# Issuing the second chunk's token load ahead of the other weights

**Profiler page.** The page is one execution under the profiler, slowest core; times in us unless marked ns, Lnnn a source line. Parts: engine busy times, 40 slices in busy tenths (PEclk is TensorE's granted clock), DMA queues, the critical chain, the costliest instruction groups (busy, mean ns, idle before and its releaser), DMA issues.

```text
span 452.2 us, 4949 instructions
## 1 busy us (share of the span) xinstructions
PE 371.7 (82%) x1326; PEld 194.4 (43%) x1326; DVE 339.4 (75%) x680; ACT 357.2 (79%) x579; POOL 160.0 (35%) x151
## 2 busy tenths in 40 slices
PE   0197177569945959899999999999999999999992
PEld 0164032334312325445545445555455554565540
DVE  4178999999999999846979769689899577562211
ACT  2196999879967688779987797999887977878573
POOL 2014553353135764401434703564127017053100
PEclk9997566899985798899999999999999999999997
DMA  6410000000000000000100001001000100011002
GB/s 209 159 47 24 10 14 23 1 1 23 1 1 0 0 2 0 1 0 1 23 2 1 0 0 25 1 1 23 0 2 0 25 1 0 0 25 24 2 0 46
DMA packets 10352, 8.16 MB, mean 18 GB/s; under 512 B 828, under 2 KB 9812, under 8 KB 10196
## 3 DMA queue, kind: packets, MB, share of 16 engines
q1 hardware_dynamic: 10324, 7.84, 6.4%
HBM read 5.74 MB, written 2.10 MB: 17 GB/s over the span
## 4 chain that ended last, share of the span: by engine, by line
PE 46%; DVE 20%; ACT 16%; issue 9%; POOL 3%; DMA 3%; SPq 2%; DVEq 0%; ACTq 0%; POOLq 0%
PE p L1405 9%; PE p L1390 7%; ACT L462 5%; PE p L1328 3%; PE p L1233 3%; PE p L1336 3%; DMA xtok<-x 3%; PE p L1225 3%; PE p L1317 2%; PE p L1392 2%; PE p L1311 2%; PE p L1358 2%; DVE prod L1102 2%; DVE kk L1033 2%; POOL prod L425 2%
## 5 line engine op out<-in xcount | busy, mean ns | idle before, releaser
L462 ACT ACT_TABLE_LOAD x67 | 86.0, 1283 | 1.9 <-PEq L1598 0.7
L425 POOL TENSOR_TENSOR prod<-prod 128x512 f32<-128x512 f32 (+1 forms) x48 | 71.2, 1500 | 45.2 <-DVE prod L1102 43.8
L1390 PE MATMUL p<-h,w 128*128 128x512 f32 x192 | 68.5, 482 | 0.2 <-ACT attn L688 0.2
L1405 PE MATMUL p<-he,wt 128*128 128x512 f32 x128 | 61.4, 597 | 0.0
L712 ACT ACTIVATE he<-p,be_c 128x512 f32<-128x512 f32 x64 | 42.6, 688 | 11.6 <-PE p L1392 7.6
L1102 DVE TENSOR_TENSOR prod<-p,kv 128x512 f32<-128x512 f32 x64 | 40.1, 683 | 7.4 <-PE p L1358 7.2
L1390 PEld LDWEIGHTS p<-h,w 128*128 128x128 f32 x192 | 35.9, 191 | 18.0 <-issue 12.6
L1311 PE MATMUL p<-xg,wcm 128*128 128x512 f32 x96 | 32.0, 462 | 12.5 <-DVE pr L1094 4.6
L1061 DVE TENSOR_TENSOR prod<-p,kv 128x1024 f32<-128x1024 f32 x32 | 37.3, 1218 | 3.7 <-ACT kv L665 3.6
L429 POOL TENSOR_TENSOR h<-h,h 128x512 fp32r<-128x512 f32 x8 | 10.2, 1273 | 78.4 <-ACT h L693 78.4
L1317 PE MATMUL p<-kk,wt 128*128 128x512 f32 x64 | 32.0, 609 | 5.6 <-DVE kk L1033 5.6
(11 more groups left out here) (207 smaller groups left out, 833.9 us busy)
## 6 DMA issues: line engine op xcount, KB each, us to landing
xtok<-x SPq DMA_DIRECT2D x14, 128.0 KB, 2.9
out<-otok SPq DMA_DIRECT2D x14, 128.0 KB
prod<-setup_only SPq DMA_DIRECT2D x1, 1536.0 KB, 8.1
wt<-weights SPq DMA_DIRECT2D x1, 576.0 KB, 8.2
wt<-weights SPq DMA_DIRECT2D x1, 256.0 KB, 3.5
pen<-penalty_rows SPq DMA_DIRECT2D x1, 256.0 KB, 10.4
xtok<-x SPq DMA_DIRECT2D x2, 126.0 KB
out<-otok SPq DMA_DIRECT2D x2, 126.0 KB
```

What stands on the lines that cost most here:

```text
L425: g.tensor_tensor(a, a, b, ALU.add).then_inc(s_add, 1)
L462: a.preload_act_table_set(functions)
L1390: t.matmul(ps("pre", 8 * j + e)[:, :], w1[:, wp, e * C:e * C + C], h2[j % 2][:, hp, :], start=(wp + hp == 0), stop=False)
L1405: t.matmul(ps("moe", j)[:, :], wt[:, W_2 + e * C:W_2 + e * C + C], he[:, (8 * j + e) % 3, :], start=False, stop=(e == E - 1)).then_inc(s_m ...
```

**Timings so far.**

| what | value |
|---|---|
| time, median of 3 runs (lowest to highest) | 453.23 us (452.73 to 455.48) |
| the profiled execution: its time, its span | 454.02 us, 452.2 us |
| busy: TensorE, ScalarE, VectorE, GpSimd | 82%, 79%, 75%, 35% of the span |
| granted TensorE clock, mean of the span | 0.926 |
| setup load of 1536 KB, from issue to landing | 8.1 us |
| last setup load (`pen`, 256 KB), issued at 8.00 us, to landing | 10.4 us |
| VectorE busy from 100 to 200 us | 94.62 us |
| TensorE busy from 300 to 400 us | 99.43 us |

**Computes.**

```python
x = x + _L0_attn_ref(_layernorm(x), ...)     # RWKV: LN, W_tm, recurrence over t, then LN, W_cm, relu^2, W_cp
x = x + _L0_ffn_ref(_layernorm(x), ...)      # attention over the 8 sequences at one t, LN, router, 8 experts, LN

# RWKV, time mixing
kvr = _layernorm(x, g1, b1) @ W_tm
k, v, r = jnp.split(kvr, 3, axis=-1)
k = k * tmk + x_prev * (1.0 - tmk)
...
y, new_state = _wkv(time_decay, time_first, k, v)   # scan over the tokens, carries (aa, bb)
x = x + r * y
# channel mixing
kk = xn @ W_cm
...
x = x + rr * (jnp.square(jax.nn.relu(kk)) @ W_cp)
```

**Change tried.** SyncE issues the two transfers of chunk 1's tokens (128 KB each) directly behind the four loads on `s_load_tm`, ahead of the eight loads on `s_load_rest`. All transfers, their sizes, their semaphores and the lists of the other engines are as they were.

```diff
             sp.dma_start(vec[:, :], vectors).then_inc(s_load_tm, 16)
             sp.dma_start(boot[:, U_ROWS:U_CMK], setup_only[:, U_ROWS:U_CMK]).then_inc(s_load_tm, 16)
             sp.dma_start(wt[:, 0:W_CP], weights[:, 0:W_CP]).then_inc(s_load_tm, 16)
+            load_x(1)
             sp.dma_start(cst[:, K_CENTRE:K_ALL], consts[:, K_CENTRE:K_ALL]).then_inc(s_load_rest, 16)
             sp.dma_start(boot[:, U_CMK:U_ZERO], setup_only[:, U_CMK:U_ZERO]).then_inc(s_load_rest, 16)
             sp.dma_start(wt[:, W_CP:W_QKV], weights[:, W_CP:W_QKV]).then_inc(s_load_rest, 16)
...
             sp.dma_start(b2e[:, :], b2_experts).then_inc(s_load_rest, 16)
             sp.dma_start(pen[:, :], penalty_rows).then_inc(s_load_rest, 16)
 
-            load_x(1); load_x(2); load_x(3); load_x(4); load_x(5); load_x(6); load_x(7); store(0); store(1)
+            load_x(2); load_x(3); load_x(4); load_x(5); load_x(6); load_x(7); store(0); store(1)
             store(2); store(3); store(4); store(5); store(6); store(7)
```

**Effect.** The kernel now needs 1.3% less time.

| | before | after |
|---|---|---|
| time, median (lowest to highest), 4 runs each | 453.4 us (452.73 to 455.48) | 447.74 us (446.17 to 448.13) |
| the profiled execution: its time, its span | 454.02 us, 452.2 us | 448.11 us, 446.3 us |
| granted TensorE clock, mean of the span | 0.926 | 0.918 |
| setup load of 1536 KB, issue to landing | 8.1 us | 7.8 us |
| last setup load (`pen`), issued, to landing | 8.00 us, 10.4 us | 9.57 us, 10.2 us |

The ratio of after to before is 0.9871, with a 95% interval of 0.9846 to 0.9897: the change makes the kernel 1.3% faster, 5.7 us by the medians. The spans of the two profiled executions differ by 5.9 us.

The account below looks back on a forecast made before the run. The prediction took one DMA queue to bound the kernel where the change acts, with chunk 1's tokens behind the setup loads. Its sum was 453.2 - 7.2 (chunk 2 landing earlier) + 0.5 (small losses) = 446.5 us, range 442 to 451.5.

Parts of the forecast that it names:

- Chunk 1 was to land at 9 to 10 us: Start of the kernel: chunk 1's tokens, issued at about 4.6 to 5.8 us, let its transposes start some 9.5 us earlier.
- a saving of 7.2 us: VectorE's wait for chunk 2: its load lands at 19.5 to 20 us instead of 26.95; 26.95 minus 19.7.
- Small losses of 0.5 us: Flat deduction from the saving, 0.5 us, with no place in the kernel named.
- The saving was to travel to the end: After the start: VectorE busy 94.62 of 100 us from 100 to 200 us, TensorE full behind it, hardly a swallowing wait.
- The other side: TensorE's slow-clock part stretched by the earlier start: 10 us more at half speed, about 456 us; slower by over 1% 0.04.

**Why the prediction was right.**

The main cause of the gain: in the kernel before, the load of chunk 1's tokens stood in SyncE's one queue behind 3 MB of setup data that nobody needed yet, landed at 19.1 us, and left all compute engines idle from 10.5 to 19.1 us. With the load ahead of them the tokens land at 8.9 us. How much of this arrives is set by the next load of the same kind, that of chunk 2: VectorE's statistics of it start at 20.50 us instead of 26.98, 6.48 us earlier, and the kernel ends 5.7 us earlier (453.4 to 447.74 us, 446.5 predicted). With a third buffer and chunk 2's load early too, they start at 16.44 us and the kernel takes 443.8 us; with chunk 1's load put behind the 1536 KB load they start at 24.73 us and it takes 451.35 us.

Point by point:

- Chunk 1 was to land at 9 to 10 us and its transposes to start some 9.5 us earlier. It landed at 8.93 us, and they started 10.13 us earlier. Right, and slightly better.
- Chunk 2's load was to go out near 14 us, meet a full queue and land at 19.5 to 20 us, behind setup data that are through at about 19 us, for a saving of 7.2 us. It went out at 13.17 us and landed at 20.47 us, so the term was mis-sized: 6.48 us in the profiled execution. The last setup load landed at 19.8 us there. In a second execution of the same kernel it landed at 18.4 us and the statistics started at 19.13 us, a saving of 7.85 us; chunk 2 came 0.7 us behind the setup data both times, and the forecast lies between the two. The Trainium skill, "DMA: Bandwidth & Descriptors", section "Queues, rings and completion order", says that each DMA engine consumes the descriptors of a ring in order. The trace agrees: issued into the full queue chunk 2 took 6.66 us, and 3.12 us when it was issued at 21.6 us into an empty one.
- Small losses of 0.5 us were taken off without a mechanism, so that this term is near the measured one is luck. One loss has a name now: 0.62 us where TensorE's clock falls to half among 16 small matmuls, so that short operations of VectorE start behind a product of GpSimd and end only with it (0.93 us instead of 0.27 for the first).
- The saving was to travel to the end, as VectorE and then TensorE are nearly full. Right: 5.86 us at the keys of chunk 1 (38 us), 5.5 us at the first output, 5.9 us at the end.
- The other side was more time at half clock: 10 us more of it was to eat the gain and leave about 456 us. The first half-clock part moved and did not grow. A microsecond with a mean clock of 0.78 was at half clock for 0.44 us, and worked out so at both of its ends the part lasted from 40.3 to 64.2 us before and from 31.6 to 55.5 us after, 23.9 us both times. But of the later parts one was longer (20.5 us before, 23.9 after, both between 123 and 153 us), and there was one more of 3.4 us. Over the first 200 us the rows of one microsecond add up to 61.5 us at half clock before and 68.3 us after. So 6.8 of the 10 us came, and the gain was not eaten: from the keys of chunk 1 to the end both kernels took 408.2 us. The price was too high in any case, as 10 us at half clock hold 5 us of work at full clock and cannot cost TensorE more than 5 us.

The forecast was a gain of 6.7 us, the medians give 5.7. The term of the sum that was off is the landing of chunk 2, by 0.7 us in the profiled execution; the rest is less than the 2.0 us by which executions of the changed kernel differ (446.17 to 448.13 us).

**What to carry to other kernels.**

A stretch in which every engine starts nothing while the DMA queue is busy is a question of the order of loads: look up which transfer ends it and what stands ahead of it. Then follow the next load that the early start triggers, as it will meet the traffic that was let past; the saving is read at that load's user (6.48 us here), not at the first one (10.13 us). Where a spare buffer lets that load go early too, the rest can be had: here another 3.9 us.

**What was not expected of the hardware.**

The same kernel does not always have TensorE's granted clock fall at the same place. Worked out from rows of one microsecond, a long stretch at 0.50 (1.2 of 2.4 GHz) began at 31.6 and 30.4 us in two executions of the changed kernel, and at 33.1 and 30.7 us in two of the same kernel with three pieces of TensorE work done twice to fill its gaps. TensorE had been busy for 0.85 us or more of each of the two microseconds ahead of these four, but for none of the two ahead of the next fall of the changed kernel, at 62.3 us. The filled kernel's first execution had an earlier fall as well, from 16.06 to 19.46 us, which its second did not have.

A granted clock of 1.00 does not show full speed at the start. Four transposes of one form (`x4`), in the filled kernel's first execution and then, one line, in its second:

```profile
13.71 0.60 PE L1227 MATMUL p<-cst,ztok 128*128 128x128 f32 x4
...
17.85 1.06 PE L1227 MATMUL p<-cst,ztok 128*128 128x128 f32 x4
```

```profile
13.32 1.06 PE L1227 MATMUL p<-cst,ztok 128*128 128x128 f32 x4
```

In the first execution the clock row reads 1.00 at 13.71 us and 0.50 at 17.85 us, and the lengths of 0.60 and 1.06 us fit. In the second it reads 1.00 at 13.32 us and the same four take 1.06 us all the same. The kernel before shows this on a larger scale: its four transposes took 1.12 us at 6.94 us, 1.11 us at 19.11 us and 0.60 us only at 31.56 us, all under a clock row of 1.00.

```profile
31.56 0.60 PE L1225 MATMUL p<-cst,xltok 128*128 128x128 f32 x4
```

So TensorE worked at the lengths of half clock from its first instruction until about 29 us there, and the idle time from 10.5 to 19.1 us can't be said to have left the clock up: it had not yet risen. The Trainium skill, "TensorE: Matmul & The Clock Gate", section "What's actually happening", lists 1.2 GHz as the clock of an idle engine. The lengths of these transposes agree, though the clock row does not show it. The same section calls the number of cold matmuls of one kernel "run-variable". The two executions of the filled kernel agree: one had reached the short lengths at 13.5 us, the other not before 19 us.

Some short operations of VectorE that start while a product of GpSimd runs end only with it: one took 0.27 us by itself and 0.93, 1.09 and 1.34 us under such a product.

The landing of chunk 2 in the changed kernel moved by 1.4 us from one execution to the next (statistics at 20.50 and 19.13 us), behind the same bytes in the same order.

Executions of one kernel also differ with the mean granted clock. Of 13 executions of the kernel before that were timed beside the experiments, the four with a mean of 0.919 took 454.3 to 454.58 us and the four with 0.929 or 0.930 took 451.67 to 453.2 us. No run shows which is cause and which is effect.
